# Two attention layers with FiLM: the opening of batch 0 rearranged, with v's products between the first maxima

**Profiler page.** One profiled execution on the slowest core, in us unless ns is written; L12 is line 12 of the kernel. 1 busy time (PEld: TensorE's weight loads), 2 busy tenths in 40 slices (PEclk: granted clock), 3 DMA queues, 4 the chain that ended last, 5 costly groups with the idle time before them and its releaser, 6 DMA issues.

```text
span 487.0 us, 6375 instructions
## 1 busy us (share of the span) xinstructions
PE 410.8 (84%) x2033; PEld 245.6 (50%) x2033; DVE 342.7 (70%) x784; ACT 265.0 (54%) x494; POOL 97.4 (20%) x220
## 2 busy tenths in 40 slices
PE   3858989998998999969889999699889986755844
PEld 0523736343455666626547667356446652344634
DVE  5588778577787887757869777667776741376663
ACT  2400667454668757565595676565845777321502
POOL 6982100000034300022162100221421003011000
PEclk9865899999999999969989999889989997957976
DMA  7642300312140023021600040205000000300001
GB/s 221 239 134 83 132 2 1 114 66 88 58 140 2 1 72 107 4 86 44 197 2 2 25 152 3 89 3 175 23 0 3 1 3 1 108 0 0 1 1 43
DMA packets 22330, 29.56 MB, mean 61 GB/s; under 512 B 3405, under 2 KB 12437, under 8 KB 22297
## 3 DMA queue, kind: packets, MB, share of 16 engines
q1 hardware_dynamic: 21030, 28.11, 17.8%
q10 hardware_dynamic: 1074, 1.05, 0.7%
q0 software_dynamic: 192, 0.01, 0.0%
HBM read 9.75 MB, written 2.10 MB: 24 GB/s over the span
## 4 chain that ended last, share of the span: by engine, by line
PE 65%; DVE 16%; ACT 10%; issue 5%; POOL 3%; DMA 1%; ACTq 0%; DVEq 0%
PE w_ps L1102 16%; PE m_ps L1259 13%; PE y_ps L1287 11%; PE s_ps L1271 9%; DVE negmax L1019 5%; PE w_ps L1124 4%; DVE stats_last L754 2%; PE m_ps L1102 2%; ACT probs L694 2%; ACT zn L666 1%; PE w_ps L1227 1%; ACT k_sb L634 1%; PE w_ps L1219 1%; ACT x_in L666 1%; PE w_ps L1212 1%
## 5 line engine op out<-in xcount | busy, mean ns | idle before, releaser
L1019 DVE TENSOR_REDUCE negmax<-m_ps 128x1 f32<-128x512 f32 x256 | 170.3, 684 | 72.0 <-PE m_ps L1259 71.0
L694 ACT ACTIVATE probs<-s_ps 128x512 f32<-128x512 f32 x256 | 147.5, 598 | 119.0 <-PE s_ps L1271 118.4
L1259 PE MATMUL m_ps<-k_stack,q_stack 96*128 96x512 f32 x256 | 124.6, 496 | 13.9 <-DVE negmax L1019 10.6
L1271 PE MATMUL s_ps<-q_stack,k_stack 98*128 98x512 f32 x256 | 106.0, 419 | 3.3 <-ACT probs L694 3.3
L1259 PEld LDWEIGHTS m_ps<-k_stack,q_stack 96*128 96x128 f32 x256 | 51.9, 203 | 90.6 <-DVE negmax L1019 63.5
L1287 PE MATMUL y_ps<-probs,v_aug 128*32 128x512 f32 x512 | 73.2, 640 | 0.0
L1271 PEld LDWEIGHTS s_ps<-q_stack,k_stack 98*128 98x128 f32 x256 | 50.0, 197 | 16.1 <-ACT probs L694 9.2
L464 POOL TENSOR_TENSOR newton_last<-rstd_last 128x4 f32<-128x4 f32 x27 | 5.3, 198 | 244.5 <-DVE rstd_last L770 243.1
L1124 PE MATMUL w_ps<-ident,zn 128*128 128x128 f32 x88 | 21.4, 357 | 22.3 <-DVE zn L839 12.0
L1124 PEld LDWEIGHTS w_ps<-ident,zn 128*128 128x128 f32 x88 | 13.4, 170 | 30.3 <-issue 23.3
L1102 PE MATMUL w_ps<-w_hi,at_hi 128*128 128x256 f32 (+1 forms) x78 | 25.1, 335 | 2.5 <-ACT at_hi L639 2.5
(11 more groups left out here) (254 smaller groups left out, 655.4 us busy)
## 6 DMA issues: line engine op xcount, KB each, us to landing
q_stack<-qk_hi SPq DMA_DIRECT2D x32, 128.0 KB
q_stack<-qk_lo SPq DMA_DIRECT2D x32, 128.0 KB
k_stack<-qk_hi SPq DMA_DIRECT2D x32, 128.0 KB
k_stack<-qk_lo SPq DMA_DIRECT2D x32, 128.0 KB
x_res<-in_x SPq DMA_DIRECT2D x4, 512.0 KB, 3.7
out<-x_res SPq DMA_DIRECT2D x4, 512.0 KB, 3.0
x_in<-in_x SPq DMA_DIRECT2D x3, 512.0 KB, 3.7
embw<-in_L_cond_emb_w SPq DMA_DIRECT2D x1, 1024.0 KB, 8.3
```

The lines of the kernel that those rows point to most:

```text
L694: act.activation(probs[:, k % 2, j, :], s_ps[j % 2][:, :], ACT.Exp).then_inc(S["exp"], 1)
L1019: dve.tensor_reduce(negmax[:, g % 2, TT * j + t:TT * j + t + 1], m_ps[M_BANK[TT * h + t]][:, :], AX.X, ALU.max, negate=True).then_inc(S["m ...
L1259: pe.matmul(m_ps[M_BANK[TT * h + t]][:, :], qs[g][0:ROWS_SCORE, j, P * t:P * t + P], ks[g][0:ROWS_SCORE, j, :], start=True, stop=True).the ...
L1271: pe.matmul(s_ps[j % 2][:, :], ks[g][0:ROWS_SHIFTED, j, P * c:P * c + P], qs[g][0:ROWS_SHIFTED, j, :], start=True, stop=True).then_inc(S[" ...
```

**Old kernel.**

| | before |
|---|---|
| median time | 488.67 us |
| profiled execution, its own time | 488.71 us |
| its span | 487.0 us |
| TensorE busy | 410.8 us (84%) |
| VectorE busy | 342.7 us (70%) |
| ScalarE busy | 265.0 us (54%) |
| GpSimd busy | 97.4 us (20%) |

**Computes.**

```python
xn = layer_norm(x, norm_w, norm_b)
q = (xn @ q_w + q_b).reshape(Bx, Tx, H, -1)
k = (xn @ k_w + k_b).reshape(Bx, Tx, H, -1)
att = jnp.einsum('bnhl,bmhl->bnmh', q, k)
att = att + (1.0 - mask) * -1000000.0
att = jax.nn.softmax(att, axis=2)
v = ((xn @ v_w + v_b) * src_mask[:, :, None]).reshape(Bx, Tx, H, -1)
y = jnp.einsum('bnmh,bmhl->bnhl', att, v).reshape(Bx, Tx, Dx)
e = jax.nn.silu(emb) @ emb_w + emb_b          # FiLM's scale and shift
h = layer_norm(y, sb_norm_w, sb_norm_b) * (1.0 + scale) + shift
x = x + (jax.nn.silu(h) @ out_w + out_b)
```

**Change tried.** The opening of batch 0 is put in another order on all five engines. VectorE no longer permutes the weights (ScalarE does), nor makes the mask row (GpSimd does, in every batch); it does the Newton steps of the first normalisation and half of its scaling. The extra rows of stack 0 are set by GpSimd, ScalarE and VectorE. Group 0's copies wait for qk_hi and qk_lo one by one. The loads of the FiLM weights and output biases (embw, outb) stand behind the copies of group 2 on SP's queue. TensorE runs products of constants (keep_busy) in its waits. Of the 24 maxima ahead of step 0, 20 stay there and 4 go to the ends of steps 0 to 3; v's four groups of products stand between them, behind maxima 4, 6, 8 and 10. The work on the condition (cond_t, cond_h, cond_s) moves from the opening to steps 2 and 3. The diff, cut:

```diff
+MASK_STEP = 5
+CONDITION_STEP = 2
+V_BEHIND = (4, 6, 8, 10)
...
+        START_MAXIMA = HG * TT + 4
+        def maxima_at(b, k, place):
+            left = max(0, TT * LEAD - START_MAXIMA - k) if b == 0 else 0
+            more = 1 if left > 0 and place == TT - 1 else 0
+            n = M_COUNT * b + TT * (LEAD + k) + place - left
+            return [(i // M_COUNT, i % M_COUNT // TT, i % TT) for i in range(n, n + 1 + more) if i < B * M_COUNT]
...
             for name, n in PLACES[k][place]:
+                if first and name == "v":
+                    continue
...
+            sp.dma_start(mrow[:, :], mask_BxS_ff1[0:1, :]).then_inc(S["mrow_in"], 16)
...
-            for i, w in enumerate((emb_w0, emb_w1)):
-                sp.dma_start(embw[:, i, :, :], w.rearrange("(c p) n -> p c n", p=P)).then_inc(emb_in, 16)
-            for i, v in enumerate((out_b0, out_b1)):
-                sp.dma_start(outb[:, i, :], v.rearrange("(a n) -> a n", a=1).broadcast_to([P, D])).then_inc(outb_in, 16)
...
-                    sp.wait_ge(stack_set, 3 * g + 3)
+                    if g == 0:
+                        sp.wait_ge(first_rows_set, 2)
+                    sp.wait_ge(stack_set, 3 * g + 1)
...
-                    if at_start:
+                    if at_start and g > 0:
                         sp.wait_ge(S["qk_lo"], 2 * mc + i + 1)
                     for r, src in enumerate(order):
+                        if at_start and g == 0:
+                            sp.wait_ge(S["qk_hi" if src is qk_hi else "qk_lo"], i + 1)
...
             for g in range(3):
                 fill_group(0, g, True)
-            shift_rows(0, 0)
+            for i, w in enumerate((emb_w0, emb_w1)):
+                sp.dma_start(embw[:, i, :, :], w.rearrange("(c p) n -> p c n", p=P)).then_inc(emb_in, 16)
...
+            pool.memset(qs[0][ROW_MASK:ROW_MAX, :, :].bitcast(F32), 1.0).then_inc(stack_set, 1)
...
+                if k == MASK_STEP and not last:
+                    mask_row(b + 1)
...
+            mask_row(0)
-            piece("ls_next", 0, 0)
-            pool.wait_ge(S["newton_next"], NEWTON)
-            stack_rows(0)
...
+            act.activation(ks[0][ROW_MASK:ROW_MAX, :, :],
+                           zero_col[ROW_MASK:ROW_MAX, :].unsqueeze(2).broadcast_to([ROW_MAX - ROW_MASK, HG, T]),
+                           ACT.Copy).then_inc(first_rows_set, 1)
+            permute(Q0)
             act.wait_ge(cols_set, 1)
-            for w in (Q0, K0):
-                act.wait_ge(perm_set, w + 1)
-                weight_hi(w)
+            weight_hi(Q0)
             piece("z_next", 0, 0)
-            piece("z_next", 1, 0)
+            permute(K0)
             piece("zt", 0, 0)
             piece("zt", 1, 0)
+            weight_hi(K0)
...
+            act.wait_ge(S["zt_mm"], 2)
+            act.dma_start(x_in[:, :, :], tiles(x[1])).then_inc(S["x_in"], 16)
...
+            for n in range(2):
+                piece("v", n, 0)
...
+            newton_fused(dve, "next", "newton_next", 0)
+            dve.wait_ge(S["newton_next"], NEWTON)
+            for i in (2, 3):
+                dve.tensor_scalar(x_in[:, i, :], x_in[:, i, :], ln["next"]["y"][:, i:i + 1],
+                                  ln["next"]["shift"][:, i:i + 1], ALU.mult, ALU.add).then_inc(z_dve, 1)
...
-                if k == 3 and not last:
-                    mask_row(b + 1)
+                if first and k == CONDITION_STEP + 1:
+                    dve.wait_ge(cond_set, 2)
+                    dve.scalar_tensor_tensor(cond_s[:, :], cond_t[:, :], 1.0, cond_h[:, :], ALU.add, ALU.mult)\
+                       .then_inc(cond_set, 1)
...
-            mask_row(0)
...
-            for h in range(LEAD):
-                for t in range(TT):
-                    maximum(0, h, t)
-                if h == HG:
+            mask_cols(0)
+            for i in range(START_MAXIMA):
+                maximum(0, i // TT, i % TT)
+                if i == HG * TT - 1:
                     piece("c", 0, 0)
...
+            def keep_busy(bank, count):
+                for _ in range(count):
+                    pe.matmul(bank[:, :], ones_two[:, :], ones_two[:, :].unsqueeze(1).broadcast_to([P, TT, P]),
+                              start=True, stop=True)
...
-            def full_step(b, k, first, last):
-                if k == 0:
-                    for i in range(W_BANKS):
-                        free[i] = (S["m_red"], at("m_red", b, TT * LEAD + 1))
...
+            keep_busy(s_ps[0], 8)
             pe.wait_ge(ident_set, 2)
             pe.wait_ge(norm_in, 16 * 4)
             pe.transpose(y_ps[0][:, 0:8], nrows[:, :], ident[0:8, 0:8]).then_inc(cols_mm, 1)
+            keep_busy(s_ps[0], 4)
             pe.wait_ge(cols_set, 1)
-            pe.wait_ge(perm_set, 2)
-            shift_product(m_ps[0][0:1, :], NB0, lambda c: wperm[:, :, c, :])
+            pe.wait_ge(wqk_in, 16)
+            pe.wait_ge(wk_in, 16)
+            shift_product(m_ps[0][0:1, :], NB0, lambda c: wraw[:, 0:2, c, :])
+            keep_busy(s_ps[0], 2)
             piece("zt", 0, 0)
             piece("zt", 1, 0)
...
+            keep_busy(s_ps[0], 4)
             for n in range(4):
+                pe.wait_ge(w_lo_set, 2 * min(n, 1) + 2)
                 piece("qk", n, 0)
...
-            pe.wait_ge(bias_set, 5)
-            pe.wait_ge(cols_set, 3)
-            for h in range(LEAD):
-                for t in range(TT):
-                    maxima_scores(0, h, t)
-                if h == HG:
+            for i in range(START_MAXIMA):
+                maxima_scores(0, i // TT, i % TT)
+                if i in V_BEHIND:
+                    piece("v", V_BEHIND.index(i) // 2, 0, part=V_BEHIND.index(i) % 2)
+                if i == HG * TT:
                     piece("c", 0, 0)
```

More of the change, by code:

```diff
@@ L145, in film_seq_kernel @@
         three_halves = sb("three_halves", [P, TT])
+        warm = sb("warm", [P, TT])
+        zero_col = sb("zero_col", [P, 1])
         ln = {n: dict(stats=sb(f"stats_{n}", [P, TT, 6]), sum=sb(f"sum_{n}", [P, TT, 2]),
@@ L176, in film_seq_kernel @@
         hid_rows, perm_set, bias_mm, bias_set = sem("hid_rows"), sem("perm_set"), sem("bias_mm"), sem("bias_set")
+        bias_b, wk_in = sem("bias_b"), sem("wk_in")
         cond_set, film_mm, film_set = sem("cond_set"), sem("film_mm"), sem("film_set")
         w_hi_set, w_lo_set, stack_set = sem("w_hi_set"), sem("w_lo_set"), sem("stack_set")
+        first_rows_set, z_dve, const_cols = sem("first_rows_set"), sem("z_dve"), sem("const_cols")
         PER = {}
@@ L339, in words @@
                 return ap.bitcast(F32)
+            sp.dma_start(mrow[:, :], mask_BxS_ff1[0:1, :]).then_inc(S["mrow_in"], 16)
             for i, v in enumerate((norm_w0, norm_b0, norm_w1, norm_b1)):
                 sp.dma_start(nrows[KC * i:KC * i + KC, :], v.rearrange("(c p) -> c p", p=P)).then_inc(norm_in, 16)
+            for i, v in enumerate((q_b0, k_b0, v_b0)):
+                sp.dma_start(brow[:, i, :], v.rearrange("(a n) -> a n", a=1)).then_inc(bias_in, 16)
             row = 0
@@ L411, in step @@
             def step(b, k, first, last):
-                if k == 0 and not last:
+                if k == 0 and not first and not last:
                     load_batch(b + 1)
@@ L420, in step @@
                     if first and k == 0:
-                        sp.wait_ge(stack_set, 12)
+                        sp.wait_ge(stack_set, 10)
                     fill_group(*{0: (b, 3), 8: (b + 1, 1), 12: (b + 1, 2)}[k])
@@ L429, in step @@
                     sp.wait_ge(S["m_red"], at("m_red", b, TT * (k + LEAD) + 1))
+                    sp.wait_ge(S["mrow_lo"], at("mrow_lo", b + 1, 1))
                     fill_group(b + 1, 0)
@@ L439, in _ @@
                 fill_group(0, g, True)
-            shift_rows(0, 0)
+            for i, w in enumerate((emb_w0, emb_w1)):
+                sp.dma_start(embw[:, i, :, :], w.rearrange("(c p) n -> p c n", p=P)).then_inc(emb_in, 16)
+            for i, v in enumerate((out_b0, out_b1)):
+                sp.dma_start(outb[:, i, :], v.rearrange("(a n) -> a n", a=1).broadcast_to([P, D])).then_inc(outb_in, 16)
             def tail(b):
@@ L501, in _ @@
                                base=0, pattern=[[-1, P]], channel_multiplier=1).then_inc(ident_set, 1)
[L502 to L505, removed]
+            pool.wait_ge(ident_set, 2)
+            pool.memset(qs[0][ROW_MASK:ROW_MAX, :, :].bitcast(F32), 1.0).then_inc(stack_set, 1)
+            pool.wait_ge(stack_set, 1)
             def piece(name, n, b, in_tail=False):
@@ L535, in piece, with mask_row @@
                                        ALU.subtract).then_inc(S[f + "_lo"], 1)
+            def mask_row(b):
+                pool.wait_ge(S["mrow_in"], at("mrow_in", b, 16))
+                pool.tensor_scalar(mrow[:, :], mrow[:, :], -1.0, MASK_PENALTY, ALU.add, ALU.mult)\
+                   .then_inc(S["mrow_shift"], 1)
+                pool.wait_ge(S["mrow_shift"], at("mrow_shift", b, 1))
```

(120 more changed lines are left out.)

15 lines of the change are left out of this document (1 added, 14 removed).

**Estimate beforehand.** Until 28 us one chain through all engines was taken to set the pace, and TensorE to bound the steps behind. 4.5 + 1.8 + 3.2 - 2 + 3.3 - 2 = 8.8 us less, about 479.8 us, range 475.5 to 484.5.

**After the run.** New time over old: 0.9922, so faster.

The changed kernel takes 486.61 us (median of 20 executions, 484.47 to 490.53), the kernel before 490.22 us (20 executions, 488.58 to 492.89). The ratio is 0.9922, with a 95% interval of 0.9907 to 0.9938: faster by 0.8%, 3.8 us on 490, where 8.8 us were forecast.

A forecast was written before the change was run, and what follows sets the result against it.

The forecast's parts named there:

- the first maximum comes 6.3 us earlier: Opening of batch 0: 4.5 us off the first maximum, plus 1.8 from moving cond_h out of the maxima's way.
- the mask row's 2.7 us: Opening: part of the 4.5 us off the first maximum, from giving the mask row to GpSimd instead of VectorE.
- 20 maxima instead of 24 ahead of step 0: Ahead of step 0: four fewer maxima at 0.79 us each, at a granted clock of 0.50, give 3.2 us.
- v's products between them cost 2: Between the maxima: v's products free at full clock, about 4 us at half clock; 2 taken.
- the late loads cost nothing: Loads of embw and outb behind group 2's copies: the prediction's sum holds no term for them.
- v's absence from step 1: Steps: four groups of v's products leave, 0.71 and 0.12 us each at full clock, 3.3 us gained in all.
- the four maxima take 2 back: Steps 0 to 3: the four moved maxima return at 0.25 to 0.70 us each, 1 to 3 us; 2 taken.
- moving cond_h: Opening: taking the 1.77 us of cond_h out of the maxima's way gives 1.8 us more.
- the clock would be at half for part of the maxima: Maxima ahead of step 0: extra products may hold the clock, but the wait for copies follows them; half clock partly expected.
- The way to the other side: Opening: ScalarE the new chain, copies no earlier, clock 0.50, v's products 6.6 us, four maxima 3; about 490 us.
- what is saved in the opening reaches the end: Steps behind the opening: bound by TensorE, so the opening's saving should reach the kernel's end.

**Why the prediction was too high.**

The kernel became 0.8% faster (ratio 0.9922) where 1.8%, 8.8 us, was forecast. The shorter opening came nearly as large as said. The main cause of the small outcome is a wait that the sum left out, 3.0 us for two copies of 8 KB behind late loads; the second is a term of the wrong sign, the steps behind the opening. By the traces 6.3 us of the forecast are missing at the first turn of y: 3.0 by the wait, 2.2 by the steps, 1.1 by the opening. By the medians, taking the wait away gave back 2.3 of the 5.0 us missing.

- **Forecast: the first maximum comes 6.3 us earlier** (4.5 by the mask row off VectorE and earlier copies, 1.8 by cond_h moved). Measured: its reduction starts at 24.71 us instead of 30.07, 5.4 us, 0.9 less than said: 3.9 of it at the maximum's product (24.17 instead of 28.07), 1.5 behind it, where cond_h stood. The direction is right, but before the change this product waited for VectorE's own_key and not for group 0's last copy, so it counted when VectorE came to own_key, and the earlier copy alone would have brought nothing. With only the loads moved late in the kernel before, that product still waited for own_key, at 27.88 us. Now the chain ends on the copy, issued at 19.65 us, with 4.48 us for its landing. What the mask row's 2.7 us gave by themselves was not tested.
- **Forecast: 20 maxima instead of 24 ahead of step 0 give 3.2 us, v's products between them cost 2.** With the large loads held until crow had landed, step 0 starts at 42.48 us instead of 48.93, 6.45 us earlier; 7.5 were forecast for this and the first point together. v cost the first sixteen maxima only 0.75 us (14.55 us with v between them, 13.80 with v in step 1), as the clock rose to 1.00 behind its second group and the next maxima went at 0.70 us each. The turning of the maxima, now behind the sixteenth, leaves VectorE idle for 0.60 us.
- **Forecast: the late loads cost nothing; no term was given for them.** This is the step that failed, the largest single miss. The loads of embw and outb (2.25 MB) are issued from 34.87 us, crow's copies at 39.03 and 39.67. The DMA engines are then 0.80 to 0.87 busy, and crow_lo lands 5.8 us after its issue instead of 1.9. Step 0 waits until 45.50 us. With the loads held until crow had landed it began at 42.48 and the kernel took 484.26 us, 2.3 less than the changed one. Putting the loads back to the front gained nothing: crow lands in 1.9 us, but group 0's last copy takes 8.81 us, the first maximum comes at 29.00 and the kernel takes 487.62 us. The page "DMA: Bandwidth & Descriptors" of the Trainium skill, section "Issuing engines are not separate DMA queues", says that copies of all issuing engines end on the same 16 DMA engines and interleave; the trace agrees: crow's copies were issued by ScalarE, the loads by SP, and 8 KB took 5.8 us.
- **Forecast: v's absence from step 1 gives 3.3 us and the four maxima take 2 back, 1.3 in all.** Measured: from the first score to y's first turn it takes 26.67 us instead of 25.75, 0.9 longer; this step had the wrong sign. v's absence is worth 1.7 us by the trace (28.35 us with it put back), not 3.3. The full-clock price did not hold: without v step 1 took 6.04 us instead of 7.88, and TensorE was busy in the whole of it at a mean clock of 0.54, where with v it had 0.90. The four maxima took 1.2 us net up to y's turn (25.2 us without them, 26.4 with them), but three of them took 1.9 us in steps 0 to 2 alone. In the kernel without them the clock fell in step 3, and 0.8 us of the difference was lost again.
- **Forecast: moving cond_h gives 1.8 us; no price for where it goes.** In steps 2 and 3 the condition stands in the chain of waits, with 0.2 us on ScalarE and 1.19 for cond_s on VectorE. cond_s took 1.28 us beside GpSimd's mask row, and 0.17 in the kernel with 24 maxima first, where the mask row ended just as cond_s began. The 1.4 us of the mask row that left VectorE's chain in the same steps, a gain that the sum left out too, about make up for it. That balance is read from the chains; no run changed it alone.
- **Forecast: the clock would be at half for part of the maxima; nothing was said of the steps.** It was 0.50 up to about 55 us, ten us into the steps, where in the kernel before it was back at 1.00 at 53 us, four us into them. With the loads held and TensorE's gaps filled the clock stayed at 1.00 until 52 us, and steps 0 and 1 took 8.50 us instead of 10.27, VectorE being busy in 8.20 of them. Then it fell to 0.50 in step 2, which took 6.19 us instead of 4.30, and the time was 484.50 us, the same. So the low clock cost some 1.8 us in these steps, and that filling did not win them.
- **The way to the other side that the prediction named** (ScalarE the new chain, no earlier copies, about 490 us) is not what happened: group 0's last copy was issued 5.15 us earlier. The number missed for other reasons. (Its own sum, 488.67 less 8.8, gives 479.9 and not 479.8.)
- **Forecast: what is saved in the opening reaches the end.** 2.5 us are left at the first turn of y. The profiled executions keep them into the steps of the last batch (a product of the second layer's attention starts at 390.37 us instead of 393.27), and lose 1.7 behind that, where the clock was 0.70 against 0.74 from 400 to 440 us; that the clock is the reason is not shown. The medians differ by 3.6 us. Whether the mask row's 1.4 us on VectorE, taken away ahead of each later batch too, makes the difference of 1.1 was not tested.

The sum at y's first turn, from the traces: 6.45 for the opening, less 3.0 for crow's wait, less 0.9 for the steps, is 2.5 us. v between the maxima is what keeps the gain in the medians: with v put back in step 1 the kernel took 489.93 us (ratio 0.999).

**What to carry to other kernels.**

When a load is moved out of the way of one chain, list every small copy that will be issued while it runs, on whatever queue, and which engine waits for it: here two 8 KB copies at the head of step 0. Make the large load wait for the small copy's semaphore, since both places ahead of that cost more (487.62 us at the front and 486.61 just ahead of the small copies, against 484.26). A piece taken off TensorE is worth its full-clock duration only if the clock is the same without it: here 3.3 us of products were worth 1.7, as the step ran at 0.54 instead of 0.90. And when the clock is held up in one stretch, look at the next: here VectorE, busy in 8.20 of 8.50 us, left TensorE idle, and the fall came one step later.

**What the runs showed of the hardware.**

- A copy of 8 KB took 1.8 to 2.2 us from issue to landing with no large load beside it, 2.8 to 3.0 us at the end of the large loads, and 4.7 to 6.1 us in their midst. A copy of 128 KB into a stack took 8.81 us instead of 4.48 with the loads at the front.
- In the opening before, VectorE's cast of 1x512 took 1.99 us while GpSimd ran a memset, against 0.41 us in later batches; GpSimd's own took 0.60 us. The 16-column cond_h took 1.77 us beside another memset, and the 16-column cond_s 1.28 us beside GpSimd's mask row against 0.17 without it.
- TensorE's clock was at 1.00 through the first 20 us with products of constants in the waits, and q's first product took 1.39 us (x6) instead of 2.86. It fell to 0.50 after the wait for group 0's copies (20.8 to 24.2 us), rose in the midst of v's products (near 31.5 us) and fell again near 38.4 us, as the last maxima ran with gaps. The page "TensorE: Matmul & The Clock Gate" of the Trainium skill, section "HAM oscillation — how this bites in real kernels", describes such falls behind waits for DMA; the trace agrees in the first of the two.
